# Operand parts of an attention stage kept in DRAM with a 64-byte gap behind each 1 KB row

## The diff under test

Each row of 512 bf16 numbers in `parts_dram` lies in a row of 544, of which 32 (64 bytes) are not used. Rows thus start 1,088 bytes apart instead of 1,024. The eight rows of one partition are no longer one contiguous run of 8 KB, so each load is written with the eight pieces as a dimension of their own: 384 pieces of 1 KB in place of 48 of 8 KB. The start of one partition's rows is 17 KB from that of the next, where it was 16 KB. Stores, their number, the bytes moved, the destinations and the waits stay as they are.

```diff
-    parts_dram = nc.dram_tensor("parts_dram", (3, B, len(PRODUCTS), P, T), BF16).ap()
+    parts_dram = nc.dram_tensor("parts_dram", (3, B, len(PRODUCTS), P, T + 32), BF16).ap()[..., 0:T]
...
-                src = parts_dram[n, b].rearrange("m (d x h) t -> x (m d) (h t)", x=2, h=NP)
+                src = parts_dram[n, b].rearrange("m (d x h) t -> x (m d) h t", x=2, h=NP)
...
-                load(b, 0, lambda rows: qs[u][rows, :, :].rearrange("r h t -> r (h t)"), qk_loaded, qk_issued)
-                load(b, 1, lambda rows: ks[u][rows, WIN:], qk_loaded, qk_issued)
+                load(b, 0, lambda rows: qs[u][rows, :, :], qk_loaded, qk_issued)
+                load(b, 1, lambda rows: ks[u][rows, WIN:].rearrange("r (h t) -> r h t", h=NP), qk_loaded, qk_issued)
...
-                load(b, 2, lambda rows: k2s[u][rows, :, :].rearrange("r h t -> r (h t)"), k2_loaded, k2_issued)
+                load(b, 2, lambda rows: k2s[u][rows, :, :], k2_loaded, k2_issued)
```

## What the kernel has to compute

```python
h = rmsnorm(layernorm(x), norm_w)
q, k, v = h @ Wq, h @ Wk, h @ Wv            # each (8, 512, 16 heads, 8)
q_phi = taylor_feature_map(q @ Wqf)         # 1, x, and the pairs x_i * x_j
k_phi = taylor_feature_map(k @ Wkf)
A = einsum('bchf,bshf->bhcs', q_phi, k_phi) * causal
lin = (A @ v + carried) / (A.sum(-1) + carried + eps)      # linear attention
s = einsum('bqhd,bkhd->bhqk', q, k) / sqrt(8)              # sliding window
win = softmax(where(allowed, s, -inf)) @ v
x = x + layernorm(x) + concat([lin, win]) @ Wout
```

## Baseline

| what | before |
|---|---|
| time, median of 3 runs (lowest to highest) | 978.0 us (977.78 to 980.23) |
| the profiled execution: its own time, its span | 981.91 us, 979.9 us |
| TensorE matmul busy | 733.4 us (75%) |
| VectorE, ScalarE, GpSimd busy | 483.5, 390.1, 412.3 us |
| store of one part, 128 KB, x144 | 1.9 us to landing |
| load of one half of an operand, 384 KB, x48 | 4.6 to 4.7 us to landing |
| first and last of these loads issued at | 31.2 us, 350.1 us |

### Its profile

How to read it: one execution, slowest core, us unless ns; L and a number is a source line. 1 busy time by engine, 2 the same in 40 slices (tenths; PEclk the granted TensorE clock), 3 DMA queues, 4 the chain that set the end, 5 groups by cost and what they waited for, 6 DMA issues and landing times. The chain is left out here.

```text
span 979.9 us, 21875 instructions
## 1 busy us (share of the span) xinstructions
PE 733.4 (75%) x8403; PEld 442.1 (45%) x8403; DVE 483.5 (49%) x1070; ACT 390.1 (40%) x537; POOL 412.3 (42%) x633
## 2 busy tenths in 40 slices
PE   4089888988889899855499999718673728999980
PEld 2034454544444445455156655504332715656550
DVE  6964444535454434165623333247898672333332
ACT  1047666766666677711123322214331112223320
POOL 3754333332424253330235555354886113555540
PEclk9679999999999999965599999957896559999995
DMA  4884443443434320045301111130000051111116
GB/s 131 161 194 136 90 111 89 130 114 86 102 101 126 89 41 7 3 144 160 57 22 37 38 36 38 29 97 0 0 1 1 6 90 25 38 38 36 36 31 174
DMA packets 66178, 69.73 MB, mean 71 GB/s; under 512 B 11488, under 2 KB 60256, under 8 KB 63776
## 3 DMA queue, kind: packets, MB, share of 16 engines
q1 hardware_dynamic: 61088, 58.07, 24.4%
q0 software_dynamic: 4992, 10.27, 4.2%
HBM read 37.61 MB, written 30.70 MB: 70 GB/s over the span
## 5 line engine op out<-in xcount | busy, mean ns | idle before, releaser
L397 POOL TENSOR_SCALAR_AFFINE_SELECT prob<-prob 128x256 f32<-128x256 f32 x256 | 103.6, 420 | 217.6 <-ACT prob L449 215.8
L449 ACT ACTIVATE prob<-scores 128x768 f32<-128x768 f32 (+1 forms) x192 | 164.9, 884 | 74.4 <-PE scores L590 73.3
L1072 DVE TENSOR_TENSOR ffn_hg<-ffn_up,ffn_sa 128x512 f32<-128x512 f32 x78 | 54.0, 693 | 185.3 <-PE ffn_up L1115 185.3
L639 PE MATMUL acc<-prob,vpad 128*32 128x64 f32 (+4 forms) x3072 | 129.2, 298 | 12.8 <-issue 11.5
L1042 POOL DMA_INDIRECT y_dram<-ffn_yo,tokens x78 | 76.8, 985 | 129.6 <-DVE ffn_yo L1081 127.8
L1055 ACT ACTIVATE ffn_sa<-ffn_up 128x512 f32<-128x512 f32 x78 | 46.6, 597 | 208.0 <-PE ffn_up L1105 208.0
L1031 POOL DMA_INDIRECT ffn_xt<-ffn_xn_dram,tokens x78 | 75.7, 971 | 97.3 <-SPq L997 74.1
L560 DVE TENSOR_REDUCE mx<-scores 128x8 f32<-128x1024 f32 x64 | 78.0, 1223 | 66.8 <-PE scores L620 66.3
L1105 PE MATMUL ffn_up<-w1s,ffn_xTs 128*128 x156 | 90.3, 661 | 20.7 <-issue 15.6
L590 PE MATMUL scores<-qs,k2s 48*128 48x256 bf16 (+3 forms) x512 | 69.4, 310 | 30.8 <-DMA ks<-parts_dram 23.2
L1129 PEld LDWEIGHTS ffn_y_ps<-w2s,ffn_hgT 128*128 128x128 f32 x624 | 76.0, 192 | 22.1 <-issue 22.1
(11 more groups left out here) (216 smaller groups left out, 1153.4 us busy)
## 6 DMA issues: line engine op xcount, KB each, us to landing
parts_dram<-parts SPq DMA_DIRECT2D x144, 128.0 KB, 1.9
k2s<-parts_dram SPq DMA_DIRECT2D x16, 384.0 KB, 4.7
qs<-parts_dram SPq DMA_DIRECT2D x16, 384.0 KB, 4.7
ks<-parts_dram SPq DMA_DIRECT2D x16, 384.0 KB, 4.6
ffn_xn_dram<-xn SPq DMA_DIRECT2D x8, 516.0 KB, 9.6
w1s<-in_L_ffn_w_dram SPq DMA_DIRECT2D x8, 512.0 KB, 7.7
yg<-y_dram SPq DMA_DIRECT2D x8, 512.0 KB, 6.3
w2s<-in_L_ffn_w_dram SPq DMA_DIRECT2D x8, 256.0 KB, 8.3
```

What stands on the lines that cost most here:

```text
L397: sel = nc.gpsimd.affine_select(out=m, in_=m, compare_op=ALU.is_ge, fill=0.0, base=0, pattern=[[0, 2], [1, P]], channel_multiplier=-1)
L449: nc.scalar.activation(prob[:, n % RP, a, :].rearrange("p (h n) -> p h n", h=2)[:, :, 0:w], ps.rearrange("p (h n) -> p h n", h=2)[:, :, 0: ...
L639: mm = nc.tensor.matmul(acc[32 * g:32 * g + 32, j // 2, col:col + width], vpad[u][:, w, 4 * g + j, :], prob[:, n % RP, a, at[hh]:at[hh] + ...
```

## On the chip

New time over old: 1.006, so slower.

The changed kernel takes 984.6 us (median of 8 runs, 983.5 to 987.63) against 977.89 us before: a ratio of 1.006, with a 95% interval of 1.0032 to 1.0087. It is slower by about 6.7 us. Timed again later, on another occasion, it took 982.1 us against 978.1 us, a ratio of 1.0032 (1.0007 to 1.0058). The sign is the same in both; the size lies between 4 and 7 us. One profiled execution, that of the kernel with 8 KB pieces 17 KB apart, was a slow one (993.78 us, where the median of that kernel's other executions is 986.0 us), so its trace is read for single transfers alone.

The account below looks back on a forecast made before the run. It took the stretch from the first six loads' issue to TensorE's start (31.2 to 49.03 us) as what can move the end; weighing no effect against a gain up to 3 us gave 977.2 us, range 973.5 to 982 us.

Parts of the forecast that it names:

- later loads land under TensorE's own work: After TensorE's single 23.2 us wait, for sequence 0: a faster or somewhat slower load there should cost nothing.
- The rate of the first six loads: From 31.2 us to TensorE's start at 49.03 us: something holds these loads to 139 GB/s, about 16 us.
- the destination: First six loads: writing 48 partitions of one half at a time holds them back, held likelier; time change near zero.
- GpSimd's masks cap a gain at 3 us: TensorE's first sums, at 63.19 us, need two masks, so could start at about 60.2 us however fast loads are.
- The stores cost nothing: Stores to `parts_dram` keep their count and size, so no effect was expected of them.
- The way to the slower side: First loads: eight times as many pieces off round addresses take 20 us, not 16, TensorE waiting in full; slower 0.16.

## Looking back

### Why the prediction was wrong

The main cause of the slowdown is the loads of sequences 2 to 7, which no engine waits for: with these loads left out, the kernel before took 970.2 us and the changed one 970.3 us, where with them they took 977.9 and 984.6 us. They cost through stops of TensorE for its instructions, which come in packets of 16 KB over the DMA engines that the loads use, and through the lower clock behind long stops.

- **The step that failed: later loads land under TensorE's own work, so a somewhat slower one costs nothing.** I looked for waits on the data alone. In the trace of the changed kernel TensorE stops in the middle of 64 equal matmuls for 3.12 us while two loads are in flight, and goes on 1.37 us after an instruction packet has come; at the same place before, the stop was 2.30 us. Such stops sum to 19.9 us in the attention before (from 84 to 425 us) and 13.1 us with the later loads left out. Behind the long ones the granted clock fell to 0.50 (1.2 GHz): from 84 to 400 us for 13.7 us in the trace of the changed kernel, 3.4 us before, and not at all without the later loads. When the loads were kept but moved, six together, beside the long matmuls, the stops in the short matmuls that sum weights and values fell from 11.3 to 3.6 us and new ones of up to 6.72 us came beside the moved loads (990.0 us). The Trainium skill (Runtime: NRT & Kernel Launch, Instruction fetch mechanics) says that the sequencer fetches 16 KB blocks through its own DMA queue and that the cost is "mostly hidden". The trace agrees on the packets, 71 of 16 KB on a queue of their own; on the hiding it agrees only in part, since beside 51 packets from 84 to 425 us stand 19.9 us of stops.
- **Why the changed loads cost more than the old ones is settled only in part.** The later loads land in 4.78 us on average, before in 4.55 us, and queue 1 holds the engines for 26.1% of the span in place of 24.4% (4.72 us and 25.5% in a second trace of the changed kernel). What the loss consists of can be added up. At 1.2 GHz 64 matmuls took 1.94 us in place of 1.10 us, so 0.43 of such time is lost, an estimate. In nine traces, those of all kernels timed here but the one with 8 KB pieces 17 KB apart, the attention's last addition starts between 416.3 and 440.1 us; with the stops and this loss taken off, between 401.9 and 405.9 us. So little besides these two is left. In the changed kernel's two traces the stops sum to 0.4 and 2.4 us more than before and the lower clock costs some 4.4 and 3.0 us more (by the same estimate), while the attention ended 3.1 and 4.1 us later: the larger part is the clock. What is open is why these loads bring more of both. Pieces of 1 KB alone, for two thirds of the loads and at the old addresses in DRAM, made the kernel 0.22% slower (979.9 us, interval 0.01 to 0.42%). The rest may lie in the addresses or in the scatter between timings: gaps of 256 bytes and of 1 KB gave 986.2 and 986.6 us, of which a start of TensorE 2.1 us later, in their traces, may be a part, so neither the start at multiples of 64 bytes nor the loss of a power-of-two pitch is the reason. The Trainium skill (DMA: Bandwidth & Descriptors, Queues, rings and completion order) says that an engine takes its queues in turn, a packet at a time; an instruction packet would then wait for what of the loads is ahead of it. No run here shows the order on one engine.
- **The rate of the first six loads is set by something that the change leaves alone: it held for this change.** They took from 31.16 us to TensorE's start at 48.97 us, 17.8 us, as before; the prediction put them at about 16 us. That it was the destination is not shown, and the addresses in DRAM do count: with 8 KB pieces at a 17 KB pitch the same stretch took 15.4 us (34.55 to 49.98 us), behind slower stores, and with gaps of 256 bytes and 1 KB behind each row about 19.0 us.
- **GpSimd's masks cap a gain at 3 us: never tested**, since the first loads were no faster.
- **The stores cost nothing: right.** They land in 1.9 us as before, and with the later loads left out the padded kernel is as fast as the other.
- **The way to the slower side, first loads a quarter slower and 982 us: the time came near by luck, the way did not.** With the gap of 64 bytes the first loads took as long as before (17.8 us), and the loss came later, under the loads of sequences 2 to 7.

The range of 973.5 to 982 us missed 984.6 us (the later timing, 982.1 us, lies at its edge), and its chance of a slowdown, 0.16, was too low, since it priced only the loads that somebody waits for.

### What to carry to other kernels

A transfer that nobody waits for is not free where an engine runs through many short instructions: look for idle time put down to "issue" in the middle of a run of equal instructions, and see whether the instruction queue's packets come later while the transfer is in flight. Ask of each transfer which stretch of the instruction stream it stands beside, and keep large loads from piling up ahead of that fetch. Before changing a transfer's form, leave the transfer out once: the loads cost 7.5 us here, and none of five other layouts of them was faster than the first.

### What the runs showed of the hardware that was not expected

- TensorE resumed 1.2 to 1.7 us after an instruction packet had come, in each stop for instructions of 0.6 us or more in the attention of four traces (before, after, before without the later loads, and after with its loads moved).
- Six loads of 384 KB in the queue at once went with a stop of 6.72 us for one instruction packet.
- The 8 KB pieces at a 17 KB pitch went faster in the first six loads (15.4 us to TensorE's start in place of 17.8 us), but no faster two at a time (4.53 and 4.55 us). Why is open.
- Gaps of 256 bytes and of 1 KB behind rows of 1 KB made the first six loads slower (about 19.0 us to TensorE's start in place of 17.8 us), and a gap of 64 bytes did not (17.8 us).
- The granted clock fell to 1.2 GHz behind stops of TensorE of 2.07, 2.46 and 3.12 us in the trace of the changed kernel; before, it stayed at 2.4 GHz behind one of 2.30 us, and fell behind two of 1.37 and 0.83 us that came within 6 us.
- Stores of 128 KB whose target was written as 16 rows of 8 pieces landed in 2.4 us; the same 1 KB pieces written as 128 rows in 1.9 us.
